# Rectified features on ScalarE, a residual added on VectorE, and a new order of calls in a one-core attention and FFN layer

## The edit

The minimum is made on ScalarE for all four batches, as `relu(-x)`, and the exponential takes it with a scale of -1. `residual_in` and `evac_x2` are gone; `project_out` starts its own accumulation, and VectorE adds its result to `xs` (`first_residual`), after which the statistics are taken from `xs`. `project_qk` does its four products with the high part first and waits for the low part only behind them. The calls of all engines stand in a new order, which fills most of the diff; below are the changed functions, the store of batch 0 moved ahead of the last `load_max`, and of the order the beginning of VectorE's list, up to the fourth batch's layer norm, and the part of TensorE's list from the first output projection to the fourth batch's projections.

```diff
@@ -323,8 +323,9 @@
             for k in range(5, 7):
                 load_max(k)
             load_stacks(3, 1)
+            store(0)
             load_max(7)
-            for k in range(0, 4):
+            for k in range(1, 4):
                 store(k)
             sp.wait_ge(y_out, 16 * TT * NB)
 
@@ -366,8 +367,10 @@
                                v_bank[b][:].rearrange("p t (h e) -> p t h e", e=HD), ACT.Copy).then_inc(v_sb, 1)
 
             def exp_elu(b):
+                act.wait_ge(rope_sum, DC * (b + 1))
+                act.activation(elu, roped[:], ACT.Relu, scale=-1.0).then_inc(neg_s, 1)
                 act.wait_ge(neg_s, b + 1)
-                act.activation(elu, elu, ACT.Exp).then_inc(elu_s, 1)
+                act.activation(elu, elu, ACT.Exp, scale=-1.0).then_inc(elu_s, 1)
 
             def evac_kfT(b):
                 act.wait_ge(kfT_ps, b + 1)
@@ -412,10 +415,6 @@
                     act.wait_ge(fly, 2)
                 act.activation(att[:, gs, :], pv_bank[:], ACT.Copy).then_inc(att_sb, 1)
 
-            def evac_x2(b):
-                act.wait_ge(ln_stats, TT * (LN[(2, b)] + 1))
-                act.activation(xs[:, b], pv_bank[:], ACT.Copy).then_inc(x2_s, 1)
-
             def evac_h2T(b):
                 act.wait_ge(h2T_ps, b + 1)
                 if b >= 1:
@@ -689,10 +678,6 @@
                 pool.wait_ge(part_hi_s, DC * b + c + 1)
                 pool.wait_ge(stack_in[c], stack_count(b - 1))
                 pool.tensor_tensor(part_lo[:, c], roped[:, c], part_hi[:, c].bitcast(F32), ALU.subtract).then_inc(part_lo_s, 1)
-
-            def negative_part(b):
-                pool.wait_ge(rope_sum, DC * (b + 1))
-                pool.tensor_scalar(elu, roped[:], 0.0, None, ALU.min).then_inc(neg_s, 1)
 
             def hid_low(n):
                 if n is None:
@@ -803,12 +789,11 @@
                 if which == 1:
                     dve.wait_ge(x_in[b], 16)
                 else:
-                    dve.wait_ge(wo_ps, b + 1)
-                src = xs[:, b] if which == 1 else pv_bank
+                    dve.wait_ge(x2_s, b + 1)
                 if n >= 1:
                     dve.wait_ge(ln_mv, TT * n)
                 for tt in range(TT):
-                    dve.bn_stats(stats[:, tt, :], src[:, tt, :]).then_inc(ln_stats, 1)
+                    dve.bn_stats(stats[:, tt, :], xs[:, b, tt, :]).then_inc(ln_stats, 1)
                 if n >= 1:
                     dve.wait_ge(ln_xn, TT * n)
                 for tt in range(TT):
@@ -821,8 +806,6 @@
 
             def ln_normalise(n):
                 which, b = LN_ORDER[n]
-                if which == 2:
-                    dve.wait_ge(x2_s, b + 1)
                 dve.wait_ge(ln_rstd, n + 1)
                 if n >= 1:
                     dve.wait_ge(*xn_read(n - 1))
@@ -865,10 +848,6 @@
             def first_low_part(c):
                 dve.wait_ge(part_hi_s, c + 1)
                 dve.tensor_tensor(part_lo[:, c], roped[:, c], part_hi[:, c].bitcast(F32), ALU.subtract).then_inc(part_lo_s, 1)
-
-            def early_negative_part(b):
-                dve.wait_ge(rope_sum, DC * (b + 1))
-                dve.tensor_scalar(elu, roped[:], 0.0, None, ALU.min).then_inc(neg_s, 1)
 
             def features(b):
 
@@ -944,6 +923,10 @@
                 dve.scalar_tensor_tensor(out=nmT_lo[:], in0=max_bank(g)[0:TT * HH, 0, 0:P], scalar=-1.0,
                                          in1=nmT_hi[:].bitcast(F32), op0=ALU.mult, op1=ALU.subtract).then_inc(nm_lo_s, 1)
 
+            def first_residual(b):
+                dve.wait_ge(wo_ps, b + 1)
+                dve.tensor_tensor(xs[:, b], xs[:, b], pv_bank[:], ALU.add).then_inc(x2_s, 1)
+
             def ffn_gate(n):
 
                 if n is None:
@@ -977,33 +959,30 @@
                 dve.tensor_tensor(wqkv_lo[:, m], wqkv_raw[:, m], wqkv_hi[:, m].bitcast(F32), ALU.subtract).then_inc(wqkv_lo_s, 1)
                 if m == 0:
                     low_hT(0)
+            rope_product(0, 0)
             ln_statistics(1)
-            for k in range(0, 2):
-                rope_product(0, k)
+            rope_product(0, 1)
             first_rope_sum(0)
+            ln_normalise(1)
             rope_product(0, 2)
-            ln_normalise(1)
             first_low_part(0)
             rope_product(0, 3)
-            gate_weights()
+            low_hT(1)
             first_rope_sum(1)
-            early_negative_part(0)
-            low_hT(1)
             first_low_part(1)
+            for k in range(0, 8):
+                row_maximum(k)
             features(0)
-            for k in range(0, 8):
-                row_maximum(k)
-            rope_product(1, 0)
             low_max(0)
-            for k in range(1, 4):
+            for k in range(0, 4):
                 rope_product(1, k)
             for k in range(8, 11):
                 row_maximum(k)
+            ln_statistics(2)
+            row_maximum(11)
             memory_strips(0)
-            early_negative_part(1)
-            for k in range(11, 13):
-                row_maximum(k)
-            ln_statistics(2)
+            row_maximum(12)
+            gate_weights()
             for k in range(13, 15):
                 row_maximum(k)
             ln_normalise(2)
@@ -1012,96 +991,103 @@
             low_hT(2)
             low_max(1)
             weights(0, 0)
+            for k in range(16, 18):
+                row_maximum(k)
             rope_product(2, 0)
-            for k in range(16, 18):
+            for k in range(18, 20):
                 row_maximum(k)
             memory_strips(1)
-            for k in range(18, 22):
-                row_maximum(k)
-            for k in range(1, 4):
+            for k in range(20, 22):
+                row_maximum(k)
+            combine(0, 0)
+            row_maximum(22)
+            for k in range(1, 3):
                 rope_product(2, k)
-            for k in range(22, 24):
-                row_maximum(k)
-            combine(0, 0)
+            row_maximum(23)
+            rope_product(2, 3)
             low_max(2)
             combine(0, 1)
+            row_maximum(24)
             features(2)
-            row_maximum(24)
+            first_residual(0)
             ln_statistics(3)
-            for k in range(25, 27):
-                row_maximum(k)
+            row_maximum(25)
             ln_normalise(3)
-            for k in range(27, 30):
+            for k in range(26, 28):
                 row_maximum(k)
             low_h2T(0)
+            for k in range(28, 30):
+                row_maximum(k)
             ln_statistics(4)
+            ffn_gate(0)
+            for k in range(30, 34):
+                row_maximum(k)
             memory_strips(2)
-            row_maximum(30)
+            low_max(3)
+            row_maximum(34)
+            ffn_gate(1)
+            for k in range(35, 37):
+                row_maximum(k)
+            ffn_gate(2)
+            for k in range(37, 40):
+                row_maximum(k)
             weights(1, 0)
-            row_maximum(31)
             ln_normalise(4)
-            ffn_gate(0)
-            for k in range(32, 35):
-                row_maximum(k)
-            low_hT(3)
-            row_maximum(35)
-            low_max(3)
-            for k in range(1, 3):
-                ffn_gate(k)
-            for k in range(36, 40):
-                row_maximum(k)
-            combine(1, 0)
             ffn_gate(3)
             low_max(4)
...
@@ -1155,7 +1143,6 @@
 
             def project_qk(b, part):
                 pe.wait_ge(hT_hi_s, b + 1)
-                pe.wait_ge(hT_lo_s, b + 1)
                 if part < 2 and b == 0:
                     pe.wait_ge(wqkv_hi_s, part + 1)
                     pe.wait_ge(wqkv_lo_s, part + 1)
@@ -1163,8 +1150,11 @@
                 bank = claim(head_bank(b, c)) if m == 0 else head_bank(b, c)
                 cols = slice(c * P, c * P + P)
                 for k in range(DC):
-                    mm = three(bank[:, m, :], (wqkv_hi[:, m, k, cols], wqkv_lo[:, m, k, cols]),
-                               (hT_hi[:, k, :], hT_lo[:, k, :]), k == 0, k == DC - 1)
+                    for w in (wqkv_hi, wqkv_lo):
+                        pe.matmul(bank[:, m, :], w[:, m, k, cols], hT_hi[:, k, :], start=(k == 0 and w is wqkv_hi), stop=False)
+                pe.wait_ge(hT_lo_s, b + 1)
+                for k in range(DC):
+                    mm = pe.matmul(bank[:, m, :], wqkv_hi[:, m, k, cols], hT_lo[:, k, :], start=False, stop=(k == DC - 1))
                 if m == 1:
                     mm.then_inc(qk_ps, 1)
                 free[bank.name] = (rope_prod, 4 * (b + 1))
@@ -1261,22 +1251,15 @@
                 mm.then_inc(lin_ps, 1)
                 free[bank.name] = (lin_sb, 2 * b + c + 1)
 
-            def residual_in(b):
-
-                bank = claim(pv_bank)
-                for tt in range(TT):
-
-                    pe.matmul(bank[:, tt, :], ident, xs[:, b, tt, :], start=(tt == 0), stop=False, skip_group_check=True)
-
```

(241 more changed lines are left out.)

430 lines of the change are left out of this document (190 added, 240 removed).

## The computation

```python
x = x + attention(layernorm(x))     # x: (4, 256, 256)
x = x + ffn(layernorm(x))

# attention: 16 heads of 16; q and k are rotated by position
k_feat = elu(k) + 1.0;  q_feat = elu(q) + 1.0
memory = einsum('bhsd,bhse->bhde', k_feat, v)
mem_out = einsum('bhsd,bhde->bhse', q_feat, memory) / einsum('bhsd,bhd->bhs', q_feat, k_feat.sum(axis=2))
attn = softmax(q @ k.T / 4) @ v
out = (g * mem_out + (1.0 - g) * attn) @ Wo.T      # g = sigmoid(gate)

# ffn, 1024 wide
out = fwht(silu(x @ W1.T) * (x @ W3.T)) @ W2.T     # fwht: Walsh-Hadamard transform
```

## The kernel as it stood

| | before |
|---|---|
| time, median of 3 | 198.59 us |
| profiled execution, its own time | 199.61 us |
| its span | 197.8 us |
| granted TensorE clock, mean | 0.983 of full speed |
| TensorE busy | 182.5 us (92%), 1480 matmuls |
| VectorE busy | 156.5 us (79%), 315 instructions |
| ScalarE busy | 99.2 us (50%), 199 instructions |
| GpSimd busy | 89.7 us (45%), 83 instructions |
| TensorE waits for `xn` of a layer norm before transposing it to `pv_bank` | 4.7 us in 4 waits |
| TensorE waits for the combined heads before an output projection | 3.2 us in 1 wait |

### One profiled run, no edit

The page is one execution under the profiler, slowest core; times in us unless marked ns, Lnnn a source line. Parts: engine busy times, 40 slices in busy tenths (PEclk is TensorE's granted clock), DMA queues, the critical chain, the costliest instruction groups (busy, mean ns, idle before and its releaser), DMA issues.

```text
span 197.8 us, 4093 instructions
## 1 busy us (share of the span) xinstructions
PE 182.5 (92%) x1480; PEld 161.7 (82%) x1480; DVE 156.5 (79%) x315; ACT 99.2 (50%) x199; POOL 89.7 (45%) x83
## 2 busy tenths in 40 slices
PE   7896999979997699999996999999999999989993
PEld 3494799947866597999786989979987997979993
DVE  7499988999999989879788899877596594761661
ACT  3441872953687180627764633745464476133340
POOL 7848094999489033141577420342050143043342
PEclk9999799999999799999999999999999999999999
DMA  5995431341032006000330140014000210000101
GB/s 174 344 410 173 112 103 49 118 134 34 0 88 81 0 3 163 0 10 1 82 86 0 51 116 3 0 36 133 2 3 0 70 43 2 0 3 0 55 3 53
DMA packets 12768, 13.54 MB, mean 68 GB/s; under 512 B 1516, under 2 KB 11980, under 8 KB 12748
## 3 DMA queue, kind: packets, MB, share of 16 engines
q1 hardware_dynamic: 11356, 12.10, 20.0%
q10 hardware_dynamic: 1392, 1.19, 2.1%
HBM read 5.71 MB, written 1.05 MB: 34 GB/s over the span
## 4 chain that ended last, share of the span: by engine, by line
PE 65%; DVE 18%; issue 11%; POOL 3%; ACT 1%; DVEq 0%; POOLq 0%; ACTq 0%
PE score_bank L1300 7%; PE score_bank L1193 7%; PE down_bank L1322 6%; PE exp_bank L1300 6%; PE score_bank L1353 5%; PE exp_bank L1212 5%; DVE xn L830 4%; DVE rowmax_pad L846 4%; PE pv_bank L1227 4%; PE score_bank L1304 3%; PE down_bank L1326 3%; PE exp_bank L1304 3%; DVE ginv L921 2%; DVE prod L857 2%; PE pv_bank L1278 2%
## 5 line engine op out<-in xcount | busy, mean ns | idle before, releaser
L703 POOL TENSOR_TENSOR hid_lo<-wide_raw,hid_hi 128x256 fp32r<-128x256 f32 x32 | 24.1, 760 | 58.0 <-ACT hid_hi L438 57.9
L846 DVE TENSOR_REDUCE rowmax_pad<-score_bank 128x2 f32<-128x512 f32 x64 | 42.1, 684 | 6.5 <-PE score_bank L1193 6.2
L404 ACT ACTIVATE prob<-exp_bank 128x512 f32<-128x512 f32 x48 | 27.6, 599 | 15.7 <-PE exp_bank L1212 15.5
L1193 PE MATMUL score_bank<-k_stack,q_stack 128*128 128x256 f32 x128 | 26.1, 300 | 0.2
L1212 PE MATMUL exp_bank<-q_stack,k_stack 128*128 128x256 f32 x128 | 25.9, 300 | 0.2 <-ACT prob L404 0.2
L1193 PEld LDWEIGHTS score_bank<-k_stack,q_stack 128*128 128x128 f32 x128 | 19.4, 193 | 2.4 <-DVE rowmax_pad L846 1.2
L1300 PE MATMUL score_bank<-h2T_hi,w_hi 128*128 128x256 f32 x80 | 21.4, 291 | 0.0
L1212 PEld LDWEIGHTS exp_bank<-q_stack,k_stack 128*128 128x128 f32 x128 | 19.7, 194 | 1.0 <-ACT prob L404 0.6
L1300 PE MATMUL score_bank<-h2T_hi,w_lo 128*128 128x256 f32 x80 | 20.5, 280 | 0.0
L438 ACT ACTIVATE hid_hi<-wide_raw 128x256 fp32r<-128x256 f32 x32 | 13.2, 416 | 12.4 <-DVE wide_raw L956 9.0
L1322 PE MATMUL down_bank<-w_hi,hid_hi 128*128 128x256 f32 x64 | 16.9, 287 | 0.0
(11 more groups left out here) (150 smaller groups left out, 493.0 us busy)
## 6 DMA issues: line engine op xcount, KB each, us to landing
q_stack<-part_hi SPq DMA_DIRECT2D x16, 128.0 KB
k_stack<-part_hi SPq DMA_DIRECT2D x14, 128.0 KB
xs<-in_x SPq DMA_DIRECT2D x4, 256.0 KB, 3.1
prob<-in_w2T SPq DMA_DIRECT2D x1, 1024.0 KB, 9.6
wide_raw<-in_w1T SPq DMA_DIRECT2D x1, 1024.0 KB, 11.7
wide_raw<-in_w3T SPq DMA_DIRECT2D x1, 1024.0 KB, 12.7
q_stack<-part_lo SPq DMA_DIRECT2D x8, 128.0 KB
out_y<-xs SPq DMA_DIRECT2D x8, 128.0 KB, 1.8
```

What stands on the lines that cost most here:

```text
L404: act.activation(prob_of(n), exp_bank[n % 2][:], ACT.Exp, scale=SCALE).then_inc(prob_s, 1)
L703: pool.tensor_tensor(hid_lo[:, n % 3, :], ffn_work[n % 3], hid_hi[:, n % 3, :].bitcast(F32), ALU.subtract).then_inc(hid_lo_s, 1)
L846: dve.tensor_reduce(rowmax[g % 2][:, h, :], score_bank[n % 2][:], AX.X, ALU.max).then_inc(rowmax_s, 1)
L1193: mm = pe.matmul(bank[:, tt, :], q_stack[:, h, tt * P:tt * P + P], k_stack[:, h, :], start=True, stop=True)
```

## A guess before measuring

The prediction took VectorE to bound the first attention batches and TensorE the rest, apart from some waits. It summed 2.6 + 1.0 + 1.0 - 1.4 = 3.2 us, so 198.6 becomes 195.4 us, range 191.5 to 200.0.

## Timing with the edit

Faster: a run takes 4.8% less time than it did.

The kernel after takes 189.4 us (median of 4 runs, 188.75 to 189.94) against 198.6 us before: ratio 0.952, 95% interval 0.948 to 0.957.

The account below looks back on a forecast made before the run.

Parts of the forecast that it names:

- VectorE holds the kernel in the first batches, TensorE behind them: Claimed bound: VectorE in the first attention batches, TensorE from then on, except 4.7 us of layer-norm waits and one 3.2 us wait.
- The 3.2 us wait for the combined heads: TensorE's one wait before an output projection; combining the first heads two row maxima earlier should shorten it by about 1 us.
- The minimum: Two minima of 848 ns leave VectorE's bounding stretch, one addition falls late in it: 1.0 us gained; GpSimd was no bound.
- Three of four groups of identity products: Removing TensorE's groups, one 0.86 us on the chain: the first, before the 3.2 us wait, gains nothing, the others 2.6 us.
- 1.4 us given back: Second layer norms come 0.69 us later as statistics follow the addition; perhaps two of four are exposed, costing 1.4 us.
- The strongest way to the other side: New order opens two TensorE waits like the 3.2 us one, with slow clock behind: 201 us; slower by over 1%, 0.18.

## Afterwards

### Why the prediction was wrong

The main cause of the measured 9.2 us has two halves, and the prediction held only one. The half that it missed is the place of one GpSimd call. In the kernel before, GpSimd computes the low part of W2, a subtraction of 4.56 us, while VectorE combines the second half of batch 0's heads. A 16-column product of VectorE then takes 3.77 us instead of 0.17 and ends with the GpSimd instruction, and TensorE waits 3.2 us. In the new order the call stands behind the fourth layer norm's power, and its victim is a small step of a later layer norm, behind which TensorE waits 1.5 us. With that call alone moved clear in the kernel before, it took 195.7 us beside 199.3 us; with it alone put back in the kernel after, that took 193.5 us instead of 189.4 us. Either way it is about 4 us.

The other half is the work itself, which pays in the new order. By ratios to the time before, the order with the old work in it gives 1.7% (3.4 us), the new minimum then 1.6% (3.2 us) and the new residual 1.4% (2.9 us). That the order's 3.4 us are mostly this call's is an inference, since the calls of the order were not undone one by one. The traces fit it: the combination of the second half of the heads ends at 66.2 us in the kernel before, at 62.1 us with the call alone moved clear, and at 62.3 us with the new order and the old work, and the profiled executions last 197.8, 193.8 and 193.6 us.

Step by step:

- **VectorE holds the kernel in the first batches, TensorE behind them.** Right in the main, but a part of VectorE's busy time was standing still. With the old work in the new order VectorE ran the same 315 instructions in 150.4 busy us instead of 156.5. TensorE's half clock behind its waits was not the price either: with products added to fill those waits the clock stayed up, and the old kernel took 198.75 us, ratio 0.999.
- **The 3.2 us wait for the combined heads would shrink by about 1 us, as the first combination comes two row maxima sooner.** This step failed. It took the wait for a matter of VectorE's queue. The wait is for the second half of the heads, and in both lists VectorE combines that half behind the same row maxima (0 to 23); only the first half comes two sooner. The chain of before had the real row in it, 3.79 us in the product that makes the head weights, where its like takes 0.17 us, beside GpSimd's subtraction; it was not asked why. The wait went altogether, and with it the half clock behind it.
- **The minimum: two of 0.85 us off VectorE, less one addition, 1.0 us; GpSimd's two at nothing.** Mis-sized: the minimum alone gave 3.2 us in the new order. With the old minimum put back there, GpSimd's 2.77 us minimum of batch 2 stretched a product in the combination of the second half of the heads from 0.42 to 1.29 us, and VectorE had its own two minima to do before; by the end of that combination the kernel was 1.7 us behind the one without. The other 1.5 us were not traced. The GpSimd work was counted as free because GpSimd was no bound, which leaves out that it holds up VectorE.
- **Three of four groups of identity products, 2.6 us.** Right in size for the new order: the whole residual change gave 2.9 us there, where all four groups are 3.4 us and the sum, with what it gave back, had 1.2.
- **1.4 us given back because statistics start behind the addition.** Wrong for the new order, where TensorE waits for no second layer norm at all (before, 2.8 us in three waits). The row that it was read from, a normalisation of 2.04 us, was a stall too: beside GpSimd's subtractions the pair took 2.03 us, and 0.73 us in the kernel after. In the old order more than that is given back: with the residual alone changed there the kernel took 202.0 us beside 198.5 us, ratio 1.014, and with the minimum changed too 202.9 us beside 199.2 us. So the sum put gains of the work on the old kernel's rows, where together they were a loss. Why it pays in the new order was not isolated. TensorE has scores, projections and FFN chunks there between the second projection and the transpose, and fewer VectorE instructions stand still; the new work in the old order with the GpSimd call out of the way was not run.
- **The strongest way to the other side, new waits in the new order, 201 us.** It did not come: TensorE's idle time fell from 15.3 to 11.1 us.

### What to carry to other kernels

Before pricing a wait, compare the durations of the instructions in front of it with those of their own kind: a small VectorE operation that takes twenty times its usual and ends with a GpSimd instruction is no work, and the cure is to move the GpSimd instruction. (Cutting it into shorter ones was not tried.) Where it moves to has to be chosen too, since the stall moves along: in the old order the same call gave 195.7 us in one place and 201.0 us in another, one step earlier, that looked as good. And taking work off the busiest engine in an order made for that work can cost time: with the new minimum and residual in the old order the kernel took 202.9 us against 199.2 us. A change of work is priced together with the calls that fill its place.

### What the runs showed of the hardware

While GpSimd ran a 4.5 us subtraction from SBUF to SBUF, VectorE's product of two SBUF operands (128x16) took 3.77 us for 0.17, one of 128x256 4.65 us for 0.42, the normalisation (`tensor_scalar`, 128x256) 4.58 us for 0.40, and a `tensor_scalar` on two columns 2.48 us for 0.17. In the midst of that subtraction row maxima from PSUM (0.68 us), the statistics of a layer norm (0.74 us for two) and a reciprocal (0.25 us) kept their times. A stall does not grow with the size of the victim but with what is left of the GpSimd instruction: 4.37 us were left when the one of 4.65 us started, 3.74 for the one of 3.77 and 2.45 for the one of 2.48, and where 1.25 us were left, the two-column instruction took 1.27 us.

It goes the other way too. In the kernel before, GpSimd's power on two columns took 1.64 us instead of 0.7 where it began 0.17 us behind a VectorE instruction of 1.23 us with two SBUF operands.

TensorE ran at half clock twice in the kernel before, for about 3.4 us each time (0.50 in the records); with both waits filled, the clock stayed up and the ratio of the times was 0.999 (0.997 to 1.002).
